# One language-model kernel on one core: key stage with transposed state, feature chunks of three heads, gathers straight into the kept array, value sums on TensorE

## The chip, the core and the metric

The kernel runs on one core of a Trainium2 chip. The engines are PE (TensorE, matmuls; PEld are its weight loads), DVE (VectorE), ACT (ScalarE), POOL (GpSimd) and SP (SyncE), each with its own queue of instructions; they wait for one another through semaphores. TensorE's clock is granted by the chip, as 1.00 (2.4 GHz) or 0.50 (1.2 GHz). The metric is the device time of one execution in microseconds. Before the change three runs took 498.87, 499.52 and 500.82 us.

## What is computed

The reference has three parts, each added to or fed by the hidden state `h` (8 x 512 tokens, width 192, fp32):

```python
basin = basin_coords[token_ids]                      # 64 coordinates a token
emb = einsum('bsk,dk->bsd', basin, proj_w)
h = emb / sqrt(mean(emb*emb) + 1e-8) * norm_w

x = layernorm(h)
q, k, v = (x @ W_qkv).reshape(B, N, 3, H, hd)        # 12 heads of 16
# 44 random features a head; stab: for q the row's maximum, for k the maximum of all
f(u) = (exp(u' @ proj.T - |u|^2/8 - stab) + 1e-4) / sqrt(44)
kv   = einsum('bhnm,bhnd->bhmd', f(k), v);  ksum = f(k).sum(n)
z    = 1 / einsum('bhnm,bhm->bhn', f(q), ksum)
h = h + (einsum('bhnm,bhmd->bhnd', f(q), kv) * z) @ W_proj + b_proj

x = layernorm(h); p, e = max, argmax of softmax(x @ router_w)
h = h + p * (relu(x @ wi[e]) @ wo[e])                # top-1 of 8 experts, capacity 256
```

For a batch the sum over its 512 tokens of feature times value, per head a matrix of 44 x 16, and of the feature alone, 44 x 1, is the **state**: 528 features by 17 columns per head.

## The kernel before

A batch of 512 tokens is four tiles (`TPB`) of 128 tokens on the partitions. After a start (weights folded into products, the first gathers; until about 33 us) there are three stages.

**Key stage**, eight steps of one batch each (`step_a` on every engine). POOL gathers the 64 coordinates of a batch's tokens with four indirect DMAs (L417), two batches ahead, into one of two `basin` buffers, after it has copied the indices into `idx_b` (L413). DVE splits them into two fp32r parts (`split_basin`, L779 and L780), PE transposes them (`basin_t`, L1188), ACT copies the result to `bt`. From `bt` PE makes the key scores (`key_scores`, weights `kd`, L1182 and L1183 as the two parts of a sum), the keys and values (`qkv`) and, for the batch ahead, `embed`: `h` and a quadratic form `quad`, copied out of PSUM by ACT (L572, L573, one tile at a time, the next embed waits for it). `stats` on DVE multiplies `quad` with `basin` (L791) and reduces it; POOL raises the sums to the power -1/2 (L425), which gives `scales`. DVE reduces the scores' maximum per row (`rmax`, L879), scales it to `nmax` (L882), and ACT takes the exponential of the scores into `ek` (L618). When the four tiles are through, the batch's minimum of `nmax` goes over PE (L1288), DVE (`gmin`, L851) and PE again (`spread_max`, L1201) to all partitions; DVE then forms `dmax`, `kq` and `farg`, ACT the factors (L590), and POOL the weighted values `vp` (`weigh_values`, L447). ACT (`keep`, L579) copies each gathered batch into `basin_all` for the stage that follows.

The state of a batch is made on PE (`state`, L1215) a step later: in each tile five chunks (`CH`) of 128 features are the weights (`ek`), and six heads' 102 columns of `vp` (`HW`, with `W0` the first head of a chunk) are moved past them; 20 matmuls a batch, 128 x 102 in PSUM for each chunk. Two tiles stand at the end of the step behind the batch, two in the step after that, at `j` = 0 and 1. DVE's `keep_s` (L845) takes it out of PSUM and masks the columns of heads that a feature doesn't belong to. The plain sums of the values (the constant 1e-4 of the features) are formed on POOL (L440, L442) over the four tiles and then by one matmul against ones (`sum_values`, L1206); ACT copies them to `ev_flat` (L585).

**Attend stage**, eight steps of one batch each (`step_b`, 17.4 us each, 145 to 283 us). PE makes the query scores, their features transposed (`features`, L1326 to L1328, the same five chunks), and `attend` (L1342): per tile five matmuls, the weights a chunk of features of 128 tokens, moved past them the chunk's 102 columns of `kv`, which is the scaled state (ACT L654) plus the constant part (POOL `spread` L490 and `add_constant` L499). DVE divides by the sums, and projection, layernorm and routing of the batch follow; POOL sends the rows into the experts' slots.

**Expert stage**, 39 tiles of 128 slots (299 to 480 us), PE at L1428, L1439, L1443 and L1466.

The order on each engine is the order of the code: `steps_of` runs a step function over the batches, the first and last ones unrolled, and each hand-written `wait_ge` releases what follows. POOL's queue in a key step is, in order: the value sums of the batch before, the index copy, two gathers, `weigh_values`, two gathers, the power. SP loads the late expert weights after the last state and after the last `keep`.

## Time and profile before

| | |
|---|---|
| median of three runs | 499.52 us |
| profiled execution | 496.1 us, its span 494.3 us |
| granted clock, mean | 0.961 |
| PE busy | 425.2 us, 86% of the span |
| DVE, ACT, POOL busy | 238.9, 192.3, 207.0 us |
| state matmuls (L1215) | 320 records, 38.7 us busy |
| attend matmuls (L1342) | 320 records in the trace, 42.2 us busy |

The span runs from the first to the last instruction of the core. A matmul of fp32 operands stands in the trace as two records, so 20 matmuls are 40 records. Records overlap: the duration of one is longer than the distance between the starts of two, and it is that distance, the pitch, that says what a row of matmuls costs. A row of the timeline gathers neighbouring records of one kind, with their number behind the x; in brackets stands the idle time of the engine ahead of it and what ended it. "PEclk" in the windows is the share of full clock that was granted in that stretch.

### The profile page before, as it was taken

What the parts mean: (1) busy time and instruction counts of PE and PEld (TensorE: products, weight loads), DVE (VectorE), ACT (ScalarE), POOL (GpSimd) and SP (SyncE); (2) the same over time, 40 slices, a digit from 0 to 9 for tenths busy, and PEclk for the clock granted to TensorE, in tenths of its full rate; (3) what the DMA queues carried; (4) which work ended last, traced back from release to release, by engine and by line L of the source; (5) the groups of instructions that cost most, each with busy time, mean ns of one, the idle gap of its engine ahead of it and who ended that gap; (6) DMA issues with size and microseconds to landing.
All of it is one profiled execution on the core that took longest, in us unless ns stands there. A gap on an engine that the chain in (4) does not pass through costs nothing. (4 is left out here: it accounts for less than half of the span.)

```text
span 494.3 us, 10473 instructions
## 1 busy us (share of the span) xinstructions
PE 425.2 (86%) x3122; PEld 388.8 (79%) x3123; DVE 238.9 (48%) x773; ACT 192.3 (39%) x460; POOL 207.0 (42%) x238
## 2 busy tenths in 40 slices
PE   0877888889799999999998814999999999999990
PEld 0866887878689888889886803999999999999980
DVE  1256666666555867877786371233233223322310
ACT  1146666666434343353334101333332333333320
POOL 6235667663424466584665440122222222222221
PEclk9987999999999999999999866999999999999996
DMA  8701111110019510001001731111111111111100
GB/s 182 95 3 12 12 9 11 11 13 0 1 45 286 150 36 32 3 34 35 9 27 37 216 102 43 29 41 32 36 44 33 49 49 46 36 49 49 41 21 0
DMA packets 30418, 24.17 MB, mean 49 GB/s; under 512 B 5046, under 2 KB 28522, under 8 KB 30393
## 3 DMA queue, kind: packets, MB, share of 16 engines
q1 hardware_dynamic: 25385, 15.90, 11.9%
q0 software_dynamic: 4432, 7.55, 7.0%
q10 hardware_dynamic: 576, 0.42, 0.3%
q8 instruction: 12, 0.20, 0.2%
q14 instruction: 13, 0.11, 0.1%
HBM read 15.80 MB, written 8.74 MB: 50 GB/s over the span
## 5 line engine op out<-in xcount | busy, mean ns | idle before, releaser
L553 POOL DMA_INDIRECT out<-ev_flat,oidx x39 | 45.0, 1155 | 144.3 <-DVE oidx L1124 138.1
L1466 PE MATMUL psum<-w_all,s_flat 128*128 x468 | 82.7, 327 | 0.8 <-DVE ev_flat L1129 0.8
L726 ACT ACTIVATE s_flat<-psum 128x384 f32<-128x384 f32 x78 | 34.0, 488 | 113.5 <-PE psum L1443 113.5
L1466 PEld LDWEIGHTS psum<-w_all,s_flat 128*128 128x128 f32 x468 | 75.1, 190 | 1.2 <-issue 1.1
L1129 DVE SCALAR_TENSOR_TENSOR ev_flat<-psum,ev_flat 128x192 f32<-128x192 f32 x39 | 16.3, 418 | 108.4 <-PE psum L1466 108.4
L1439 PE MATMUL psum<-ev_flat,s_flat 128*128 128x128 f32 x468 | 60.0, 279 | 1.5 <-ACT ev_flat L700 1.5
L1439 PEld LDWEIGHTS psum<-ev_flat,s_flat 128*128 128x128 f32 x468 | 58.4, 195 | 2.1 <-issue 2.1
L481 POOL DMA_INDIRECT slots<-row,slot x32 | 32.4, 1011 | 38.9 <-issue 35.6
L1342 PE MATMUL psum<-kv,features_sb 128*128 128x102 f32 x320 | 42.2, 287 | 4.6 <-POOL features_sb L523 4.6
L1342 PEld LDWEIGHTS psum<-kv,features_sb 128*128 128x128 f32 x320 | 39.0, 199 | 6.5 <-issue 3.4
L417 POOL DMA_INDIRECT basin<-in_L_tok_basin_coords,idx_b x32 | 31.6, 986 | 13.3 <-POOL idx_b L413 6.7
L1443 PE MATMUL psum<-ev_flat,s_flat 64*128 64x128 f32 x468 | 36.6, 289 | 0.0
L676 ACT ACTIVATE features_sb<-psum 128x512 f32<-128x512 f32 x40 | 24.0, 599 | 28.5 <-PE psum L1328 27.6
L914 DVE TENSOR_REDUCE smax<-psum 128x6 f32<-128x264 f32 x64 | 26.3, 430 | 14.0 <-PE psum L1183 13.1
L1443 PEld LDWEIGHTS psum<-ev_flat,s_flat 64*128 64x128 f32 x468 | 29.2, 187 | 4.8 <-issue 0.2
L1108 DVE COPY s_flat<-w_all 128x768 f32 x39 | 21.9, 560 | 17.3 <-issue 17.3
L425 POOL TENSOR_TENSOR scales<-pow_in,neg_half 128x8 f32<-128x8 f32 (+1 forms) x8 | 13.4, 1673 | 34.6 <-DVE pow_in L798 34.6
L1428 PE MATMUL psum<-cst,ev_flat 128*128 128x128 f32 x78 | 17.3, 304 | 11.8 <-DVE ev_flat L1101 11.8
L523 POOL TENSOR_SCALAR features_sb<-features_sb 128x1024 f32<-128x1024 f32 (+1 forms) x24 | 21.9, 911 | 12.8 <-ACT features_sb L676 8.0
L879 DVE TENSOR_REDUCE rmax<-psum 128x1 f32<-128x528 f32 x32 | 22.4, 700 | 8.9 <-PE psum L1183 8.7
L1364 PE MATMUL psum<-wp,at 97*128 97x200 f32 (+1 forms) x128 | 24.1, 332 | 0.0
L713 ACT ACTIVATE s_flat<-w_all 128x384 f32 x39 | 20.4, 523 | 7.8 <-issue 7.7
(213 smaller groups left out, 885.7 us busy)
## 6 DMA issues: line engine op xcount, KB each, us to landing
w_all<-in_L_ffn_wo SPq DMA_DIRECT2D x8, 576.0 KB, 8.4
ev_flat<-slots SPq DMA_DIRECT2D x39, 102.0 KB, 2.0
w_all<-in_L_ffn_wi SPq DMA_DIRECT2D x16, 192.0 KB, 3.3
w_all<-in_L_ffn_wi SPq DMA_DIRECT2D x16, 96.0 KB, 3.3
slots<-blank SPq DMA_DIRECT2D x1, 714.0 KB, 7.9
out<-ev_flat,oidx POOLq DMA_INDIRECT x39, 2.5
cst<-in_consts SPq DMA_DIRECT2D x1, 557.5 KB
basin<-in_L_tok_basin_coords,idx_b POOLq DMA_INDIRECT x32, 3.4
```

What stands on the lines that cost most here:

```text
L417: g.indirect_dma_start(out=basin[u][:, j, :], out_offset=None, in_=coords, in_offset=bass.IndirectOffsetOnAxis(ap=idx_b[u][:, j:j + 1], ax ...
L481: g.indirect_dma_start(out=slots, out_offset=bass.IndirectOffsetOnAxis(ap=slot[u][:, j:j + 1], axis=0), in_=row[u][:, j, :], in_offset=Non ...
L553: g.indirect_dma_start(out=out_rows, out_offset=bass.IndirectOffsetOnAxis(ap=oidx[u][:, 0:1], axis=0), in_=orow[u], in_offset=None, bounds ...
L676: a.activation(eq[:, i, :], bank(3 + (CH * u + i) % 2), ACT.Exp).then_inc(fe_r, 1)
L726: a.activation(hid[u % 2].rearrange("p (g r) n -> p r g n", r=2)[:, r], bank(hb[u % 2][r], DF // 2).rearrange("p (g n) -> p g n", n=P), AC ...
L879: link(v.tensor_reduce(rmax[u][:, j:j + 1], psum[:, q:q + 2, 0:HALF], AX.XY, ALU.max))
L914: v.tensor_reduce(smax[:, j, q * HW:(q + 1) * HW], psum[:, q, 0:HALF].rearrange("p (h m) -> p h m", m=M), AX.X, ALU.max).then_inc(smax_r, 1)
L1342: ins = mm(psum[:, (5, 2)[pair], c0:c0 + HW * VC], lhsT=eq[:, i, j * P:(j + 1) * P], rhs=kv[u][:, i * HW * VC:(i + 1) * HW * VC], start=jj ...
L1364: ins = mm(psum[:, (7, 5)[pair], jj * EXT:(jj + 1) * EXT], lhsT=at[pair][0:rows, (jj * 2 + k) * P:(jj * 2 + k + 1) * P], rhs=wp[0:rows, k, ...
L1439: mm(psum[:, hb[u][f % 2], f // 2 * P:(f // 2 + 1) * P], lhsT=wi_now[u][:, f * P:(f + 1) * P], rhs=xe[:, f % 2, :], start=f < 2, stop=Fals ...
L1443: ins = mm(psum[:, hb[u][f % 2], f // 2 * P:(f // 2 + 1) * P], lhsT=wi_now[u][r, DF + f // 2 * P:DF + (f // 2 + 1) * P], rhs=xe[r, 1 - f % ...
L1466: ins = mm(PS[:, 0:D], lhsT=hid[u % 2][:, f, :], rhs=wo_all[:, bass.ds(e, 1), f, :].rearrange("p e n -> p (e n)"), start=f == 0, stop=f == ...
```

## The change

The features are now cut into four groups of three heads (`NG`, `GH`): 132 features each (`GF`) against 51 columns (`GV`).

- **State.** The weights are 64 columns of `vp` (51 of a group and what stands behind them), the moving operand the group's 132 features; groups 0 and 2 write the lower 64 partitions of PSUM, 1 and 3 the upper: 16 matmuls a batch instead of 20. The result is transposed, so DVE copies it (`take_s`), PE turns it with three transposes (`flip_state`), and DVE masks and keeps it (`keep_s`, now two operations). Both late tiles stand at `j` = 1 now, the flip at `j` = 3.
- **Features and attend.** Chunks 0 to 3 hold the first 128 features of a group, chunk 4 the four groups' 16 left-over features (weights in `q4`, filled by `left_over` once). Attend moves 51 columns for chunks 0 to 3 and 4 x 17 for chunk 4. `kv` and the state kept have 272 columns instead of 510.
- **Gathers.** The indirect DMAs write into `basin_all` and read the indices from `idx` directly; `idx_b`, `basin`, ACT's `keep` and the waits on it are gone, SP's too.
- **Value sums.** Four matmuls add the tiles in PSUM; POOL's two additions are gone.
- **`h` and `quad`** are copied together, and POOL's key steps are unrolled.

```diff
             def gather(b, u, tiles=range(TPB)):
-                if tiles[0] == 0:
-                    g.tensor_copy(idx_b[u][:], idx[:, b, :]).then_inc(idxb_r, 1)
-                    pool.wait_ge(idxb_r, b + 1)
-                    settle(pool)
+                if tiles[0] == 0 and b >= 2:
+                    pool.wait_ge(gathered[u], b // 2 * (16 * TPB))
                 for j in tiles:
                     g.indirect_dma_start(
-                        out=basin[u][:, j, :], out_offset=None, in_=coords,
+                        out=basin_all[:, b, j, :], out_offset=None, in_=coords,
...
             def step_a(b, h, u):
-                if has(b, -1):
-                    sum_values(b - 1, 1 - u)
                 if has(b, 2):
-                    pool.wait_ge(quad_r, b + 1)
-                    pool.wait_ge(kept, b + 1)
                     gather(b + 2, u, (0, 1))
...
-                a.activation(h0[:, b, j, :], psum[:, 5, 0:EXT], ACT.Copy)
-                a.activation(quad[:, j].rearrange("p a d -> p (a d)"), psum[:, 5, EXT:EXT + P], ACT.Copy).then_inc(h0_r, 1)
+                a.activation(h0[:, b, j, :], psum[:, 5, 0:EXT + P], ACT.Copy).then_inc(h0_r, 1)
...
+            def take_s(b):
+                dve.wait_ge(s_r, b + 1)
+                by_group = PS[:, 0:2 * GF].rearrange("p (k f) -> p k f", k=2)
+                v.tensor_copy(s_t[:, 0:2 * P].rearrange("p (k f) -> p k f", k=2), by_group[:, :, 0:P])
+                for i in range(2):
+                    half = slice(i * (P // 2), (i + 1) * (P // 2))
+                    ins = v.tensor_copy(s_t[half, 2 * P:].rearrange("p (k i m) -> p k i m", k=2, i=2)[:, :, i, :],
+                                        by_group[half, :, P:GF])
+                ins.then_inc(st_ev, 1)
...
                     if j == 2 and has(b, -2):
+                        take_s(b - 2)
+                    if j == 3 and has(b, -2):
                         keep_s(b - 2)
...
-                mm(T[:, 0:D], lhsT=ones[:], rhs=vsum[:], start=True, stop=True).then_inc(vsm_r, 1)
+                for j in range(TPB):
+                    ins = mm(T[:, 0:D], lhsT=ones[:], rhs=val[u][:, j, :], start=j == 0, stop=j == TPB - 1)
...
-                    for i in range(CH):
-                        ins = mm(PS[:, i * HW * VC:(i + 1) * HW * VC], lhsT=ek[u][:, j, F0[i]:F0[i] + P],
-                                 rhs=vp[u][:, j * H + W0[i]:j * H + W0[i] + HW, :].rearrange("p h c -> p (h c)"),
+                    for n in range(NG):
+                        k, i = n // 2, n % 2
+                        c0 = j * H * VC + n * GV
+                        ins = mm(PS[i * (P // 2):(i + 1) * (P // 2), k * GF:(k + 1) * GF], lhsT=vp_flat[u][:, c0:c0 + P // 2],
+                                 rhs=ek[u][:, j, n * GF:(n + 1) * GF], start=k == 0 and j == 0, stop=k == 1 and j == TPB - 1,
...
+            def flip_state(b):
+                pe.wait_ge(st_ev, b + 1)
+                nc.tensor.transpose(PS[:, 0:P], s_t[:, 0:P], ident)
+                nc.tensor.transpose(PS[:, P:2 * P], s_t[:, P:2 * P], ident)
+                nc.tensor.transpose(PS[0:NG * LEFT, 2 * P:3 * P], s_t[:, 2 * P:], ident).then_inc(st_r, 1)
...
-                        c0 = jj * H * VC + W0[i] * VC
+                        where = psum[:, (5, 2)[pair], jj * H * VC:(jj + 1) * H * VC]
+                        where = (where[:, i * GV:(i + 1) * GV] if i < NG else
+                                 where.rearrange("p (g v) -> p g v", g=NG)[:, :, (GH - 1) * VC:GV])
...
-                                 rhs=kv[u][:, i * HW * VC:(i + 1) * HW * VC], start=jj == 0 and i == 0,
+                                 rhs=kv[u][:, i * GV:(i + 1) * GV if i < NG else N_S], start=jj == 0 and i == 0,
```

PE in a key step, from the second half of the tile `j` = 1 to the scores of `j` = 3, before (`bt` belongs to the batch, `vp` and `ek` or `features_sb` to the batch whose state is made):

```order
L1215 MATMUL psum<-vp_69,features_sb 128x102 x5
L1182 MATMUL psum<-f_h_hi,bt_62 128x328
L1183 MATMUL psum<-f_h_lo,bt_62 128x328
L1182 MATMUL psum<-f_qkv_hi,bt_61 128x384
L1183 MATMUL psum<-f_qkv_lo,bt_61 128x384
L1206 MATMUL psum<-vsum,ones 128x192
```

The same place after the change:

```order
L1230 MATMUL psum<-features_sb,vp_69 64x132 x8
L1193 MATMUL psum<-f_h_hi,bt_62 128x328
L1194 MATMUL psum<-f_h_lo,bt_62 128x328
L1193 MATMUL psum<-f_qkv_hi,bt_61 128x384
L1194 MATMUL psum<-f_qkv_lo,bt_61 128x384
L1218 MATMUL psum<-val_68,ones 128x192 x4
```

The late tiles of the state stand together here, eight matmuls of 64 x 132, where one of the two groups of five stood (the other stood ahead of the first `qkv` of the step); the value sum is four matmuls.

PE at the end of a key step, from the last `qkv` of the batch on, before:

```order
L1182 MATMUL psum<-f_h_hi,bt_62 128x328
L1183 MATMUL psum<-f_h_lo,bt_62 128x328
L1182 MATMUL psum<-f_qkv_hi,bt_61 128x384
L1183 MATMUL psum<-f_qkv_lo,bt_61 128x384
L1182 MATMUL psum<-f_kd_hi,bt_62 128x264
```

and, after the change:

```order
L1194 MATMUL psum<-f_h_lo,bt_62 128x328
L1239 MATMUL psum<-cst,s_t 128x128
L1240 MATMUL psum<-cst,s_t 128x128
L1241 MATMUL psum<-cst,s_t 16x128
L1193 MATMUL psum<-f_qkv_hi,bt_61 128x384
```

The three transposes of the flip stand between the last embed of the next batch and the last `qkv`.

PE in the attend stage, the attend block of one step, before:

```order
L1183 MATMUL psum<-f_qkv_lo,xt_72 128x192
L1342 MATMUL psum<-kv,features_sb 128x102 x20
L1352 MATMUL psum<-cst,attn 96x128 x4
L1318 MATMUL psum<-cst,sdh 24x128 x4
L1352 MATMUL psum<-cst,attn 96x128 x4
```

and, after the change:

```order
L1194 MATMUL psum<-f_qkv_lo,xt_75 128x192
L1370 MATMUL psum<-kv,features_sb 128x51 x4
L1370 MATMUL psum<-kv,features_sb 128x4x17
L1370 MATMUL psum<-kv,features_sb 128x51 x4
L1370 MATMUL psum<-kv,features_sb 128x4x17
L1370 MATMUL psum<-kv,features_sb 128x51 x4
L1370 MATMUL psum<-kv,features_sb 128x4x17
L1370 MATMUL psum<-kv,features_sb 128x51 x4
L1370 MATMUL psum<-kv,features_sb 128x4x17
L1380 MATMUL psum<-cst,attn 96x128 x4
```

The number of attend matmuls is the same, each moves fewer columns; nothing else moved here.

## Rows read from the trace of the kernel before

**Rows 1.** Windows: length; PE, PEld, DVE, ACT, POOL busy; clock, DMA share, GB/s.

```profile
82.20:94.70 12.50, 11.10 (x82) 10.04 (x83) 8.72 (x24) 8.61 (x24) 8.70 (x10) 1.00 0.12 11
...
178.80:196.20 17.40, 16.85 (x118) 15.06 (x116) 12.92 (x50) 6.96 (x13) 11.29 (x15) 1.00 0.07 25
...
299.00:480.00 181.00, 176.75 (x1470) 166.54 (x1470) 50.78 (x151) 62.87 (x154) 43.09 (x37) 0.98 0.14 40
```

**Rows 2.** Timeline of DVE in key steps: start, duration, line, operation.

```profile
57.74 0.21 DVE L882 TENSOR_SCALAR nmax<-rmax,scales 128x1 f32<-128x1 f32 x1 [0.29 <-DVE rmax L879]
...
103.82 0.69 DVE L791 TENSOR_TENSOR quad<-quad,basin 128x512 f32<-128x512 f32 x1 [1.65 <-ACT quad L573]
...
106.86 0.29 DVE L779 CAST split<-basin 128x256 fp32r<-128x256 f32 x1 [1.16 <-DMA basin<-in_L_tok_basin_coords,idx_b]
...
108.45 0.21 DVE L882 TENSOR_SCALAR nmax<-rmax,scales 128x1 f32<-128x1 f32 x1
...
120.59 0.21 DVE L882 TENSOR_SCALAR nmax<-rmax,scales 128x1 f32<-128x1 f32 x1
```

**Rows 3.** Timeline of PE in the key step from 95.31.

```profile
95.88 1.26 PE L1215 MATMUL psum<-vp,ek 128*128 128x102 f32 x10
96.91 0.42 PE L1182 MATMUL psum<-f_qkv_hi,bt 128*128 128x384 f32 x1
...
99.90 0.49 PE L1206 MATMUL psum<-vsum,ones 128*128 128x192 f32 x2
...
100.34 0.28 PE L1183 MATMUL psum<-f_kd_lo,bt 128*128 128x264 f32 x1
...
102.59 0.42 PE L1182 MATMUL psum<-f_h_hi,bt 128*128 128x328 f32 x1 [0.68 <-ACT quad L573]
```

**Rows 4.** Timeline of POOL in the same step.

```profile
94.91 0.99 POOL L440 TENSOR_TENSOR vsum<-val 128x384 f32<-128x384 f32 x1
95.98 0.59 POOL L442 TENSOR_TENSOR vsum<-vsum 128x192 f32<-128x192 f32 x1
...
97.53 1.04 POOL L417 DMA_INDIRECT basin<-in_L_tok_basin_coords,idx_b  x1 [0.82 <-POOL idx_b L413]
...
105.78 1.68 POOL L425 TENSOR_TENSOR scales<-pow_in,neg_half 128x8 f32<-128x8 f32 x1 [1.98 <-DVE pow_in L798]
```

**Rows 5.** Timeline of PE, state of the last batch.

```profile
139.04 4.61 PE L1215 MATMUL psum<-vp,ek 128*128 128x102 f32 x40
143.48 0.60 PE L1318 MATMUL psum<-cst,sdh 128*24 128x128 f32 x4
```

**Rows 6.** Chain that ended last, expert stage: start, us, what.

```profile
317.37 1.34 PE psum L1439 x12
318.71 0.87 PE psum L1443 x12
```

**Rows 7.** Timeline of ACT in the key step from 95.31.

```profile
97.63 0.42 ACT L624 ACTIVATE ksq<-psum,scales 128x192 f32<-128x192 f32 x1 [0.77 <-PE psum L1183]
...
98.38 0.34 ACT L572 ACTIVATE h<-psum 128x200 f32<-128x200 f32 x1
...
98.76 0.81 ACT L618 ACTIVATE ek<-psum,nmax,scales 128x528 f32<-128x528 f32 x1
```

**Rows 8.** Windows for L1215 alone, last key step: length; PE, PEld busy; clock, DMA.

```profile
120.60:145.30 24.70, 11.86 (x100) 11.68 (x100) 1.00 0.00 1
```

**Rows 9.** Timeline of PE in the attend step from 178.80.

```profile
187.65 0.39 PE L1372 MATMUL psum<-cnt,cst 128*128 128x8 f32 x2
...
188.11 3.57 PE L1342 MATMUL psum<-kv,features_sb 128*128 128x102 f32 x30
```

**Rows 10.** Timeline of PE at the attends of the last step.

```profile
273.17 1.33 PE L1342 MATMUL psum<-kv,features_sb 128*128 128x102 f32 x10 [3.02 <-POOL features_sb L523]
...
274.73 5.20 PE L1342 MATMUL psum<-kv,features_sb 128*128 128x102 f32 x30
```

**Rows 11.** Windows as in rows 1, inside those attends.

```profile
275.00:276.00 1.00, 1.00 (x8) 1.00 (x8) 0.69 (x6) 0.00 (x0) 0.00 (x0) 0.57 0.90 248
```

More of the change, by code:

```diff
@@ L73, in constants @@
     for i in range(CH):
-        for f in range(P):
-            feat = F0[i] + f
+        for f in range(P if i < NG else NG * LEFT):
+            head = i * GH + f // M if i < NG else f // LEFT * GH + GH - 1
             for part in range(2):
-                c[part * H + feat // M, C_IND + i * P + f] = -1.0
-            if i < CH - 1 or feat >= F0[3] + P:
-                if 0 <= feat // M - W0[i] < HW:
-                    c[f, C_MASK + i * HW + feat // M - W0[i]] = 1.0
+                c[part * H + head, C_IND + i * P + f] = -1.0
+    for f in range(P):
+        c[f, C_MASK + f // M] = 1.0
+    for f in range(NG * LEFT):
+        c[f, C_M4 + f // LEFT] = 1.0
     for p in range(KC):
@@ L170, in lm_tower @@
         idx = sb("idx", [P, NB, TPB], U32)
-        idx_b = [sb(f"idx_b{u}", [P, TPB], U32) for u in range(2)]
-        basin = [sb(f"basin{u}", [P, TPB, DB]) for u in range(2)]
         basin_all = sb("basin_all", [P, NB, TPB, DB])
@@ L186, in lm_tower @@
         val = [early(f"val{u}", [P, TPB, D]) for u in range(2)]
-        vsum2 = sb("vsum2", [P, 2, D])
-        vsum = sb("vsum", [P, D])
-        vp = [early(f"vp{u}", [P, TPB * H, VC]) for u in range(2)]
+        vp_flat = [early(f"vp{u}", [P, TPB * H * VC + 16]) for u in range(2)]
+        vp = [m[:, 0:TPB * H * VC].rearrange("p (g v) -> p g v", v=VC) for m in vp_flat]
+        s_t = early("s_t", [P, 2 * P + NG * LEFT])
+        q4 = {part: early(f"q4_{part}", [P, P], F32R, "B") for part in ("hi", "lo")}
         nmin = sb("nmin", [P, 1])
@@ L218, in lm_tower @@
         eq = features_sb[:, 0:CH * SEQ].rearrange("p (c n) -> p c n", c=CH)
-        kv = [sb(f"kv{u}", [P, CH * HW * VC]) for u in range(2)]
+        kv = [sb(f"kv{u}", [P, N_S]) for u in range(2)]
         zr = sb("zr", [P, 2, 2 * H])
@@ L429, in _ @@
             gather(1, 1)
+            for u in range(2):
+                g.memset(vp_flat[u][:, TPB * H * VC:], 0.0).then_inc(pool_const, 1)
+            g.memset(s_t[:, 2 * P:], 0.0).then_inc(pool_const, 1)
+            g.memset(s_all[:, :, NG * GV:], 0.0).then_inc(pool_const, 1)
+            pool.wait_ge(pool_const, 13)
             power(0)
@@ L463, in step_a @@
                     power(b + 1)
-            steps_of(pool, NB, step_a, ahead=2)
+            for b in range(NB):
+                step_a(b, b // 2, b % 2)
             def scaled(b, u):
@@ L499, in add_constant @@
                 g.tensor_tensor(kv[u][:], kv[u][:], ev[u], ALU.add).then_inc(kvb_r, 1)
-            pool.wait_ge(kept, NB)
+            for u in range(2):
+                pool.wait_ge(gathered[u], 16 * TPB * NB // 2)
             pool.wait_ge(scale_r, NB)
             scaled(0, 0)
-            sum_values(NB - 1, (NB - 1) % 2)
             weigh_values(NB - 1, (NB - 1) % 2)
@@ L898, in step_a @@
                 batch_max(b)
+                if isinstance(b, int) and b == 1:
+                    left_over()
                 end(b, LINKS_A0, LINKS_A)
@@ L935, in _ @@
             factor_arg(NB - 1)
+            take_s(NB - 2)
             keep_s(NB - 2)
@@ L943, in _ @@
             split_x(1, 1)
+            take_s(NB - 1)
             keep_s(NB - 1)
@@ L1007, in row_sums @@
                     j = 2 * pair + jj
-                    v.scalar_tensor_tensor(out=row[u][:, j, 0:EXT], in0=h0[:, b, j, :], scalar=scales[:, b, j:j + 1],
+                    v.scalar_tensor_tensor(out=row[u][:, j, 0:EXT], in0=h0[:, b, j, 0:EXT], scalar=scales[:, b, j:j + 1],
                                            in1=psum[:, (7, 5)[pair], jj * EXT:(jj + 1) * EXT], op0=ALU.mult, op1=ALU.add
@@ L1266, in step_a @@
                         key_scores(b, u, j + 1)
-                    if j < 2 and has(b, -2):
-                        state(b - 2, u, (2 + j,))
+                    if j == 1 and has(b, -2):
+                        state(b - 2, u, (2, 3))
+                    if j == 3 and has(b, -2):
+                        flip_state(b - 2)
                     if j in (1, 2) and has(b, 1):
@@ L1325, in features @@
                 dst = bank(3 + (CH * u + i) % 2)
[L1326 to L1327 removed]
+                hi, lo = ((f["qd"][:, i * GF:i * GF + P] for f in (f_hi, f_lo)) if i < NG else (q4["hi"], q4["lo"]))
+                mm(dst, lhsT=hi, rhs=xt[u], start=True, stop=False)
+                mm(dst, lhsT=lo, rhs=xt[u], start=False, stop=False)
                 mm(dst, lhsT=ind[:, i * P:(i + 1) * P], rhs=sdt, start=False, stop=True).then_inc(fm_r, 1)
@@ L1383, in _ @@
                 queries(0, 0, j)
-            sum_values(NB - 1)
+                if j == 0:
+                    flip_state(NB - 2)
+            sum_values(NB - 1, (NB - 1) % 2)
             state(NB - 1, (NB - 1) % 2, range(TPB))
@@ L1388, in _ @@
             x_t(1, 1)
+            flip_state(NB - 1)
             pe.wait_ge(s_free, NB + 1)
```

103 lines of the change are left out of this document (51 added, 52 removed).

## The prediction

> **What bounds the kernel now.** I read the windows by stage first. A key step at 82.20 lasts 12.5 us with PE busy for 11.10, DVE 8.72, ACT 8.61, POOL 8.70: PE is the fullest engine, not a full one, so single waits matter. An attend step at 178.80 has PE busy for 16.85 of 17.40 us. The expert stage from 299.00 has 176.75 of 181.00; the change does not touch it. The full clock is granted in both steps [rows 1]. So a microsecond of PE work or of clock in the attend stage counts almost whole; in the key stage the order of waits decides.
>
> A key step I measure from the first `nmax` of a batch to that of the next: 57.74 to 120.59 is five steps, 12.57 each. The row that splits a step is `quad`, where `stats` begins: 103.82 here, with `nmax` at 108.45, 4.63 later [rows 2]. Over the five steps the two parts average 8.37 and 4.20.
>
> In the first part PE runs key scores, `qkv`, embeds and state; at its end it waits 0.68 us for ACT's copy of `quad` (102.59) [rows 3], and `stats` follows the last copy. In the second part DVE waits 1.16 us for a gather (106.86) before it can split, reduce the next `rmax` and form `nmax` [rows 2]. That gather is late since POOL first sums values (0.99 and 0.59 us), then copies the indices and waits 0.82 for its own copy [rows 4].
>
> The median of the three runs is 499.52; the profiled execution took 496.1, its span 494.3. I sum against 496.1 and add 3.4 at the end.
>
> **Key stage, gathers and sums.** Without the two sums and the index copy POOL begins its first gather 2.6 us earlier (97.53 − 94.91) [rows 4], so all four transfers land over 2 us earlier, and DVE's wait, 1.16 in this step, goes [rows 2]. What is late next is `scales`: POOL's power starts at 105.78, 1.96 us after `quad`, and takes 1.68 [rows 4]; `nmax` needs it. With its release that is 3.8 to 3.85 us after `quad`, against 4.20 now: **−0.35** per step. A power that slips costs this whole gain, no more: POOL has nothing else due there.
>
> `sum_values` becomes four matmuls instead of one, each two records. From the start of its two records of 192 columns (99.90) to the second record of the key scores behind them (100.34) pass 0.44 us [rows 3]; less 0.12 for one record of key scores that is 0.32 for the two, 0.16 each. Six more records are **+0.96** of PE per step.
>
> **Key stage, state.** Before: 20 matmuls per batch, 40 records, 139.04 to 143.48, 0.111 each, 4.44 [rows 5]. After: 16 matmuls whose weights are 64 columns of values, alternating between the two column halves, with 132 moving features. No row shows such a pair. The nearest is the expert stage's L1443, whose 64-row halves alternate: 12 records 0.87 us, against 1.34 for 12 full ones of L1439 [rows 6]. From both sides: halves side by side, 32 records at 0.0725 = 2.32 (at twice the rate 1.8); one after the other, 32 at 0.111 = 3.55. I take 2.3, the row of alternating halves. The Trainium skill, page "TensorEngine Tiling (Array Packing)", section "Key Properties", says that different tiles load and multiply in parallel, but that changing the tiling mode drains the engine; its section "Theoretical Speedup" gives up to 2x for a dimension of at most 64. By the 2x a batch would take 1.8 us; the L1443 row reaches 1.5x of a full tile with such a switch in each group.
>
> In the first part of a step, half of the state (twice 10 records, 95.88 to 96.91, 2 × 1.03 = 2.06 us [rows 3]) becomes 16 in one piece, 1.16. With the sums that is −0.90 + 0.96, nothing. But the piece ahead of the first `qkv` goes, so ACT gets its first values 1.0 us earlier, where it now idles 0.77 at 97.63 [rows 7], and ACT is whom PE waits for at the end of this part; I count half of it, −0.45. The copies of `h` and `quad` take 0.38 together (98.38 to 98.76, where `exp` follows) [rows 7]; merged they save one start, an estimated 0.05: four of them −0.2. Against this `take_s` (256 columns and two small pieces) and a `keep_s` of 204 and 68 columns stand on DVE in place of one operation of 510 columns; `quad`, of 512, took 0.69 [rows 2], so I put them at 0.6 and 0.5. The second waits for `flip_state`, three transposes, 0.33 on PE, behind the last embed, and queued behind it are `nmin` and `stats`: +0.25. Sum of the first part **−0.4**. The late half of the state falls from 2.2 (20 at 0.111) to 1.16 beside the power: hidden.
>
> Per step −0.75, five steps **−3.75**. Steps 0 and 1 have no state or little, and gain nothing from the wait; step 1 has the sums and four small DVE copies on top: **+0.1**. In the window from 120.60 to 145.30 100 state records stand [rows 8]: 80 at 0.0725 are 5.8 instead of 11.1, −5.3; two sums +1.9, two flips +0.7: −2.7 of PE work. Where PE waits there for DVE and ACT anyway, a part is hidden; I put it at a quarter: **−2.0**. Key stage together **−5.6**, with −8 if halves run at twice the rate and every wait goes, and about 0 to −1 if halves don't overlap (the 1.2 us per batch come back).
>
> The three-head chunks give POOL and ACT smaller `kv` and spread work; PE idles only 0.55 us in the step [rows 1], so shorter helpers win at most that; I count nothing, since that idle time is not theirs alone. Startup memsets on POOL lie beside weight loading: nothing.
>
> **Attend stage.** It keeps 20 matmuls per step, 40 records, but each moves 51 columns (one in five 4x17) instead of 102. Does a narrower record finish sooner? A record with 128 columns of weights steps at 0.1135 us with 102 moving columns (30 in 3.57 less the last one's tail) and at 0.115 with 8 (four from 187.65 to 188.11) [rows 9]: it is bound by the weights, and narrower records save nothing. Bound from both sides: 0.
>
> What changes is that the array streams for half of the time in a stretch of 4.5 us in which it streamed for most of it. From the 192-column records (0.1625) a column costs 0.00085 us: 102 columns fill 0.087 of a record's 0.1135, 51 fill 0.043. And the trace shows what a lack of work does to the clock: after 3.02 us without a matmul (up to 273.17) and 2 us of attends the granted clock of the microsecond from 275 is 0.57, a fall from 2.4 to 1.2 GHz just behind its start, with PE busy throughout [rows 11]; 30 attend records took 5.20 us [rows 10] instead of 3.57 [rows 9], **+1.65** for one low stretch. So the fall came while PE was busy, on account of what lay before. If half-empty attends look to the chip as a partly idle stretch does, it falls in each step's attends. The least cost is one low stretch, 1.65; if the clock also stays low over what comes behind the attends, two, 3.3. I take 2.3 to 2.5: eight steps 8 × 2.5 = 20, less the 1.65 that the last step pays already: **+18**. Ends: six steps at 1.65 less one = +8; eight at 3.3 = +25.
>
> **Sum:** 496.1 − 5.6 + 18 = 508.5, plus 3.4: **512**.
>
> **The rivals.** (a) *The clock stays and the halves overlap*: faster. Place: attends. Every busy stretch of the attend step now keeps 1.0 [rows 1], even across the 8-column prefix records at 187.65 [rows 9]; what fell was always preceded by idle time [rows 10]. Then 496.1 − 5.6 + 3.4 = 494, from 491 to 497. It decides up to about two falls: 5.6 / 2.5 = 2.2 is the point where gain and loss are equal. The Trainium skill, page "TensorE: Matmul & The Clock Gate", section "Why this matters for your kernels", asks for no idle gaps between bursts so that throughput does not drop; here the attends follow one another without one. By that rule the clock would stay and the time would be 494; the rows at 275, where it dropped in the middle of busy matmuls, agree with it too, since a gap lay ahead. (b) *The clock falls in a few steps*, where a wait happens to lie just ahead of the attends (3.02 at 273.17 [rows 10]): two to four times 2.5 on 494, 499, from 495 to 502. (c) *The clock stays, the halves don't overlap*: key stage −0.5, 499, from 497 to 501. For it: no row has two column halves. Against: the 0.65 of [rows 6]. (d) *The change doesn't do what it says*: `scales` or `stats` turn out later and take the −0.75 per step; this ends inside (c).
>
> **Chances.** Forecast, falls in most attend steps: 0.55, its own range 502 to 521. (a) 0.25, (b) 0.12, (c) with (d) 0.08. It is not surer since no row shows a fall without idle time ahead. The range over the cases: 492 to 520. A measurement of this kernel can tell 0.5%, 2.5 us, from no change. Below 497.0 lie (a) and a little of (b): 0.28; from 497.0 to 502.0 most of (b) and (c): 0.16; above: 0.56.
>
> **What would show it.** Right: in the windows of the attend stage a granted clock under 1.00 in most steps, attend records at 0.16 or more in places, and step periods of 19 to 20 us against 17.4. State records at 0.07; DVE's `split` without a DMA wait; `quad` to `nmax` 3.8 us; the state of the last batch over 5 to 6 us before 143.48 [rows 5]. Wrong: a clock of 1.00 through the attends (then 494), state records at 0.11 (then the key stage gains nothing), or a `stats` that waits longer than now for `keep_s`.

## The result and the profile after

In one comparison the kernel before took 500.17 us (median of 4 runs, 498.87 to 501.18) and the changed one 514.33 (median of 4, 513.48 to 520.25). The ratio is 1.032, 95% interval 1.027 to 1.038: slower by 14.2 us in the medians. The profiled execution took 514.68 us, its span is 512.9, the mean granted clock 0.907 against 0.961.

The page of the changed kernel, the slices of the granted clock, of PE and the group of the attend matmuls (L1370 is what L1342 was):

```profile
PE   0877888888799999999999860899999999999991
...
PEclk9978998898999897797887865899999999999997
...
L1370 PE MATMUL psum<-kv,features_sb 128*128 128x51 f32 (+1 forms) x320 | 49.5, 318 | 3.7 <-POOL features_sb L516 3.7
```

From the 14th slice to the 23rd, most of the attend stage, the granted clock is mostly 7 or 8 where it stood at 9, with PE at 9 tenths in all but the last of them. The attend matmuls move about half of the columns and take 49.5 us instead of 42.2.

The steps by windows: five steps of the key stage from first `nmax` to first `nmax`, and the attend stage from the second step's features on, where a window runs from one start of the features to the next, and the second step, 162.65 to 181.30, is cut in two (columns as in [rows 1], to whose two steps they answer):

```profile
58.70:71.13 12.43, 9.99 (x83) 8.60 (x82) 8.76 (x28) 8.10 (x20) 7.08 (x7) 1.00 0.14 13
71.13:83.69 12.56, 10.13 (x81) 8.72 (x80) 8.72 (x27) 8.07 (x19) 7.16 (x6) 0.97 0.14 12
83.69:97.19 13.50, 11.50 (x85) 10.30 (x84) 8.88 (x28) 7.94 (x19) 7.29 (x7) 0.88 0.12 10
97.19:110.37 13.18, 11.36 (x86) 10.16 (x85) 8.83 (x27) 7.95 (x19) 7.16 (x6) 0.90 0.12 10
110.37:122.34 11.97, 10.52 (x83) 8.68 (x81) 7.93 (x26) 7.99 (x19) 3.19 (x2) 1.00 0.00 1
...
162.65:174.00 11.35, 10.85 (x74) 9.54 (x72) 9.24 (x38) 4.21 (x8) 5.29 (x8) 1.00 0.57 168
174.00:181.30 7.30, 7.30 (x46) 6.92 (x45) 3.86 (x12) 2.66 (x5) 4.41 (x5) 0.77 0.13 43
181.30:201.60 20.30, 19.80 (x117) 18.11 (x116) 12.88 (x50) 6.86 (x13) 10.80 (x14) 0.83 0.08 27
...
262.46:282.21 19.75, 19.15 (x114) 17.70 (x112) 11.81 (x46) 6.27 (x12) 9.49 (x12) 0.83 0.07 23
```

Two things stand here. The settled attend steps last 20.3 us at a mean clock of 0.83 where 17.4 at 1.00 stood. And the key steps, which were to be shorter, are hardly shorter at full clock (the first and the last of the five take 12.43 and 11.97, against 12.40 and 12.14 for the same steps of the kernel before) and 13.2 to 13.5 us long where the clock falls in them.

By stage, from the two profiled executions: the first features start at 146.57 against 145.32, +1.25; from there to the last step's features 135.64 us against 120.52, +15.1; the rest to the end of the span 230.7 against 228.5, +2.2. Together +18.6, the difference of the spans. The two executions already differ by 1.05 us where the key stage begins: the first `quad` starts at 30.60 against 29.55. The variants below, with the changed kernel's startup, have it between 28.81 and 30.73, so this microsecond is no cost of the change that can be told from chance.

The attends of one settled step, timeline of PE of the changed kernel, for [rows 9]:

```profile
208.43 1.09 PE L1370 MATMUL psum<-kv,features_sb 128*128 128x51 f32 x8
209.85 0.44 PE L1370 MATMUL psum<-kv,features_sb 128*128 128x68 f32 x2 [0.33 <-POOL features_sb L516]
210.46 0.39 PE L1400 MATMUL psum<-cnt,cst 128*128 128x8 f32 x2 [0.17 <-DVE cnt L979]
...
210.93 5.19 PE L1370 MATMUL psum<-kv,features_sb 128*128 128x51 f32 x30
215.91 1.06 PE L1380 MATMUL psum<-cst,attn 128*96 128x128 f32 x4
```

Eight narrow records at full clock take 1.09 us, as many wide ones take 1.14 (shown below, with wide attends): narrower is hardly faster, as the prediction had it. The thirty that follow take 5.19 instead of 3.57, and the clock is still low behind them: four transposes of L1380 take 1.06 instead of 0.60.

A key step at full clock, timelines of PE and DVE of the changed kernel, for [rows 2, 3]:

```profile
59.32 0.44 PE L1193 MATMUL psum<-f_qkv_hi,bt 128*128 128x384 f32 x1 [0.43 <-DVE nbatch L872]
...
60.66 1.12 PE L1230 MATMUL psum<-features_sb,vp 128*64 128x132 f32 x16
61.71 0.42 PE L1193 MATMUL psum<-f_h_hi,bt 128*128 128x328 f32 x1
...
62.47 1.46 PE L1218 MATMUL psum<-val,ones 128*128 128x192 f32 x8
63.63 0.42 PE L1193 MATMUL psum<-f_kd_hi,bt 128*128 128x264 f32 x1
...
70.06 0.38 PE L1212 MATMUL psum<-gmin,ones 1*128 1x1 f32 x2 [1.54 <-DVE gmin L856]
```

```profile
66.58 0.37 DVE L839 TENSOR_TENSOR s_flat<-psum,cst 128x204 f32 x1 [1.06 <-PE psum L1241]
...
67.11 0.69 DVE L773 TENSOR_TENSOR quad<-h,basin_all 128x512 f32 x1
...
69.06 0.29 DVE L761 CAST split<-basin_all 128x256 fp32r x1
...
71.13 0.21 DVE L888 TENSOR_SCALAR nmax<-rmax,scales 128x1 f32<-128x1 f32 x1 [0.51 <-POOL scales L425]
```

The state's 16 records take 1.05 us (60.66 to 61.71), 0.066 each: a record costs a little less than one of the row halves of [rows 6]. The four sum matmuls take 1.16 (62.47 to 63.63). `split` no longer waits for a gather; `nmax` waits for `scales` instead. PE waits 0.43 for `nbatch` where half of the state used to stand (0.22 in the next step, then not at all), DVE waits for the flip, and PE waits 1.54 us for `gmin` at the step's end (1.44 to 1.69 in the next three), where the kernel before waited 0.6 to 1.2 (0.63 at 69.40, 1.21 at 107.86).

### The profile page after: what moved, and what is told of

It is laid out like the page before. It is cut to its first block, busy times and chain, and to the rows that moved or that the text cites. A ratio compares the mean times of both kernels' runs of the same rounds, so it can differ in the third digit from the quotient of the medians.

```text
span 512.9 us, 10413 instructions
## 1 busy us (share of the span) xinstructions
PE 443.3 (86%) x3130; PEld 403.0 (79%) x3131; DVE 241.3 (47%) x810; ACT 187.9 (37%) x420; POOL 185.2 (36%) x210
## 4 chain that ended last, share of the span: by engine, by line
PE 77%; DVE 9%; issue 4%; ACT 3%; DMA 3%; POOL 2%; SPq 1%; DVEq 0%; POOLq 0%; ACTq 0%
PE psum L1497 15%; PE psum L1470 11%; PE psum L1370 8%; PE psum L1474 7%; PE psum L1193 6%; PE psum L1392 5%; PE psum L1194 4%; PE psum L1459 3%; PE psum L1380 2%; PE psum L1230 2%; PE psum L1218 2%; PE psum L1352 2%; PE psum L1353 2%; PE psum L1354 2%; ACT h L565 1%
## 5 line engine op out<-in xcount | busy, mean ns | idle before, releaser
L546 POOL DMA_INDIRECT out<-ev_flat,oidx x39 | 43.4, 1114 | 146.5 <-DVE oidx L1135 140.4
L1370 PE MATMUL psum<-kv,features_sb 128*128 128x51 f32 (+1 forms) x320 | 49.5, 318 | 3.7 <-POOL features_sb L516 3.7
L1370 PEld LDWEIGHTS psum<-kv,features_sb 128*128 128x128 f32 x320 | 46.5, 231 | 5.3 <-POOL features_sb L516 2.6
L417 POOL DMA_INDIRECT basin_all<-in_L_tok_basin_coords,idx x32 | 31.1, 973 | 9.8 <-issue 7.8
L425 POOL TENSOR_TENSOR scales<-pow_in,neg_half 128x8 f32<-128x8 f32 x8 | 13.8, 1721 | 49.5 <-DVE pow_in L781 49.5
L1392 PE MATMUL psum<-wp,at 97*128 97x200 f32 (+1 forms) x128 | 29.4, 384 | 0.0
L1459 PE MATMUL psum<-cst,ev_flat 128*128 128x128 f32 x78 | 17.3, 304 | 11.7 <-DVE ev_flat L1112 11.7
L1392 PEld LDWEIGHTS psum<-wp,at 97*128 97x128 f32 (+1 forms) x128 | 27.3, 236 | 0.1
```

The source lines that it names most:

```text
L417: g.indirect_dma_start(out=basin_all[:, b, j, :], out_offset=None, in_=coords, in_offset=bass.IndirectOffsetOnAxis(ap=idx[:, b, j:j + 1], ...
L546: g.indirect_dma_start(out=out_rows, out_offset=bass.IndirectOffsetOnAxis(ap=oidx[u][:, 0:1], axis=0), in_=orow[u], in_offset=None, bounds ...
L1370: ins = mm(where, lhsT=eq[:, i, j * P:(j + 1) * P], rhs=kv[u][:, i * GV:(i + 1) * GV if i < NG else N_S], start=jj == 0 and i == 0, stop=j ...
L1392: ins = mm(psum[:, (7, 5)[pair], jj * EXT:(jj + 1) * EXT], lhsT=at[pair][0:rows, (jj * 2 + k) * P:(jj * 2 + k + 1) * P], rhs=wp[0:rows, k, ...
L1459: ins = nc.tensor.transpose(T[:, k * P:(k + 1) * P], xn[:, k * (D - P):k * (D - P) + P], ident)
```

## The experiments

The experiments were measured in three groups, each beside its own runs of the kernel before on the same chip (medians 498.75, 499.66 and 500.10 us). Between groups the ratios are compared, within one the medians.

**Are narrow attends enough?** The kernel before, with one change:

```diff
-                        ins = mm(psum[:, (5, 2)[pair], c0:c0 + HW * VC], lhsT=eq[:, i, j * P:(j + 1) * P],
-                                 rhs=kv[u][:, i * HW * VC:(i + 1) * HW * VC], start=...
+                        off = (0, 51, 34, 51, 0)[i]
+                        ins = mm(psum[:, (5, 2)[pair], c0 + off:c0 + off + 51], lhsT=eq[:, i, j * P:(j + 1) * P],
+                                 rhs=kv[u][:, i * HW * VC + off:i * HW * VC + off + 51], start=...
```

> The kernel before, of which one thing is changed: each attend matmul moves 51 of its chunk's 102 columns, so half of the heads of each chunk are left out of the attention. Theory 1 (the clock falls because the array streams for less of the time in the attends): the granted clock goes under 1.00 once in each attend step, step periods of 20 us against 17.4, total 513 to 517. Theory 2 (what falls is a matter of the change's new chunks, layout or waits, and narrower matmuls alone cost nothing): periods of 17.4, clock 1.00 in the attends, 499 to 501.

Measured: 515.18 us against 498.75, ratio 1.033 (1.029 to 1.038). Windows of three of its attend steps:

```profile
160.85:179.50 18.65, 18.13 (x117) 16.47 (x116) 12.78 (x49) 7.19 (x13) 10.21 (x14) 0.91 0.33 101
179.50:199.81 20.31, 19.79 (x117) 18.11 (x116) 13.11 (x50) 7.08 (x13) 12.07 (x15) 0.83 0.08 27
199.81:220.13 20.32, 19.80 (x117) 18.11 (x116) 12.91 (x50) 7.07 (x13) 11.18 (x14) 0.83 0.06 21
```

The same step lengths and clock within 0.02, in a kernel that has none of the change's layout, waits or key stage. (It leaves half of the heads of each chunk out of the attention.) The narrow moving side alone costs the kernel 16 us. Theory 1.

**And the reverse:** the changed kernel with 102 columns moved again.

```diff
+                        if i < NG:
+                            c0 = (5, 2)[pair] * 512 + jj * H * VC + i * GV
+                            gap = (5, 2)[pair] * 512 + 2 * H * VC - c0
+                            where = psum.rearrange("p k n -> p (k n)")[:, c0:c0 + 2 * gap].rearrange("p (r n) -> p r n", r=2)[:, :, 0:GV]
...
-                                 rhs=kv[u][:, i * GV:(i + 1) * GV if i < NG else N_S], ...
+                                 rhs=kv[u][:, i * GV:(i + 2) * GV if i < NG else N_S], ...
```

> The kernel after, in which the matmuls of chunks 0 to 3 in attend move 102 columns again: 51 go where they went, the other 51 to unused columns of the PSUM bank. The result is the same, the number of matmuls and their weights too. Theory 1 (streaming share of the attends): clock 1.00 in attends, periods 17.4, 8 x 2.1 less, total 499 to 501, with the small key-stage differences left. Theory 2 (new layout or waits): periods stay at 20.3, total 513 to 516.

Measured: 497.87 us against 498.75, ratio 0.998 (0.995 to 1.002), so the loss of 3.2% is gone by doing more. Five key steps (four shown) and an attend step, and the attends in that step by the timeline of PE:

```profile
57.52:69.96 12.44, 10.00 (x83) 8.60 (x82) 8.77 (x28) 8.12 (x20) 7.09 (x7) 1.00 0.12 13
69.96:84.04 14.08, 11.65 (x84) 10.01 (x83) 8.80 (x27) 8.19 (x19) 7.15 (x6) 0.88 0.11 11
84.04:97.97 13.93, 11.77 (x85) 10.27 (x85) 8.89 (x27) 8.11 (x20) 7.29 (x7) 0.88 0.11 9
...
111.46:124.73 13.27, 11.82 (x83) 10.11 (x81) 8.11 (x25) 8.04 (x19) 3.18 (x2) 0.87 0.00 1
...
201.62:218.98 17.36, 16.79 (x117) 15.04 (x116) 12.90 (x50) 6.76 (x13) 10.13 (x14) 1.00 0.07 24
```

```profile
208.45 1.14 PE L1374 MATMUL psum<-kv,features_sb 128*128 128x102 f32 x8
...
210.95 3.54 PE L1374 MATMUL psum<-kv,features_sb 128*128 128x102 f32 x30
```

The attends hold 1.00, the last ones too (276.88 to 282.00), which follow a wait of 2.27 us. But in the key stage, whose code is the changed kernel's, the clock fell in each of the four steps from 69.96 on here, and only twice between 71 and 110 us there: where a fall comes differs between executions of the same code. Against the same steps at full clock (12.55, 12.47, 12.11 and 11.97 us, in the next experiment) each costs 1.3 to 1.5 us here, 1.0 to 1.1 there. That is the second cause, which the prediction had not seen.

**What makes the clock fall in the key stage?** With wide attends, four matmuls whose result is not used, ahead of the wait for `gmin`:

```diff
                 if has(b, -1):
+                    for r in range(4):
+                        mm(psum[:, 5, EXT + P:512], lhsT=ident, rhs=cst[:, 0:512 - EXT - P], start=True, stop=True)
                     spread_max(b - 1)
```

> As the one with wide attends, with four idle-time matmuls (8 records, about 1.25 us, their result is not used) on PE where a key step waits 1.5 us for gmin. Theory A (the clock falls of the key stage come from this wait together with the lighter state, and each costs 1.0 to 1.3 us): the granted clock stays 1.00 from 60 us to the end of the key stage, 5 falls of w1 less, total 4 to 6 us less. Theory B (they come from elsewhere): the falls stay, the time is the same or up to 1 us longer.

Measured: 492.82 us against 499.66, ratio 0.985 (0.981 to 0.989). Its timeline of PE, and its key steps (by windows):

```profile
79.45 0.27 PE L1315 MATMUL psum<-cst,nmin 128*1 128x128 f32 x1
79.80 1.49 PE L1283 MATMUL psum<-cst 128*128 128x184 f32 x8
81.40 0.38 PE L1212 MATMUL psum<-gmin,ones 1*128 1x1 f32 x2
```

```profile
69.84:82.39 12.55, 11.62 (x92) 9.93 (x91) 8.71 (x27) 8.09 (x19) 7.16 (x6) 1.00 0.13 12
82.39:94.86 12.47, 11.56 (x93) 10.00 (x93) 8.70 (x28) 8.21 (x20) 7.31 (x7) 1.00 0.14 11
...
106.97:118.94 11.97, 11.58 (x91) 9.83 (x89) 7.92 (x26) 7.99 (x19) 3.19 (x2) 1.00 0.01 2
```

The wait is filled, the clock is 1.00 from 45 us to the end of the key stage, and the ratio falls by 1.3%, 5 to 6.5 us. That is theory A as far as the wait goes. The first features start at 141.65 us against 150.39 with wide attends alone, 8.7 earlier; 3.3 of this is lost behind the last features (230.2 us against 226.9), where the clock fell in the last attends here and not there.

The other half of theory A, that the lighter state has a part in it, has less to stand on. The kernel before waits there too, 0.6 to 1.2 us a step, behind 2.2 us of state instead of 1.05, and kept its clock. The variant below whose state goes by halves in turn has 1.55 us of state and waits of 1.0 to 1.2 us, no longer than those of the kernel before, and the clock fell in two of its five steps:

```profile
70.84:85.41 14.57, 12.65 (x84) 11.14 (x83) 8.80 (x28) 8.20 (x19) 7.16 (x6) 0.88 0.12 11
```

So a longer wait than the kernel before has is not needed, and the lighter work ahead of it is what is left. How much is due to the state no run shows: this variant differs from wide attends alone only in it and had two such steps instead of four, but the changed kernel, with 1.05 us of state, had two as well. Nor does the filler settle the whole stage: in all five kernels with it the settled key steps hold 1.00, but in two (the narrow attends in the best key stage, and the state in pieces) the clock fell once behind them, to a mean of 0.93 and 0.80 over the last 24 to 26 us before the first features.

**Where is the state's gain?** Wide attends, value sums on POOL again, now behind its gathers, and one matmul at the step's end:

```diff
                     gather(b + 2, u, (2, 3))
+                if has(b, -1):
+                    pool_sum(b - 1, 1 - u)
...
-                for j in range(TPB):
-                    ins = mm(T[:, 0:D], lhsT=ones[:], rhs=val[u][:, j, :], start=j == 0, stop=j == TPB - 1)
+                mm(T[:, 0:D], lhsT=ones[:], rhs=vsum[:], start=True, stop=True).then_inc(vsm_r, 1)
```

> As the one with wide attends, and the value sums are formed by POOL again, behind the gathers and ahead of the power, with one matmul at the end of the step. Theory A (the four sum matmuls, 0.96 us more, stand on the path that paces the first part of a key step and take the state's gain back): key steps shorter by 0.7 to 1.0 us, 5 us less in all. Theory B (ACT and the power pace the step): under 0.3 us a step, within 1.5 us in all.

Measured: 492.57 us against 498.75, ratio 0.989 (0.984 to 0.993), 5.3 us under wide attends alone. The clock has its hand in this, both ways: the key stage has one fall instead of six (first features at 138.55, 11.8 us earlier), but the last attends run at a clock of 0.55 instead of 1.00, and the rest behind the last features is 5.8 us longer. So the length at full clock decides, from its timeline of DVE:

```profile
80.44 0.21 DVE L902 TENSOR_SCALAR nmax<-rmax,scales 128x1 f32<-128x1 f32 x1 [0.37 <-POOL scales L427]
...
88.04 1.06 DVE L787 TENSOR_TENSOR quad<-h,basin_all 128x512 f32 x1
```

From `nmax` to `quad` 7.60 us, 7.4 to 7.7 in all five steps (7.50 on average), against 8.41 (58.70 to 67.11) in the changed kernel and 8.39 on average with the wait filled. The four sum matmuls stood on the path with 0.9 us a step and took back what the state gave. `quad` to `nmax` is 0.14 longer in return, so that a step is 0.75 us shorter (11.57 against 12.32).

**The flip ahead of the last embed,** with wide attends, alone and on top of the sums on POOL:

```diff
-                    if j == 3 and has(b, -2):
+                    if j == 2 and has(b, -2):
                         flip_state(b - 2)
                     if j in (0, 2) and has(b, 1):
                         embed(b + 1, 1 - u, j + j // 2)
```

> As the one with wide attends, and PE flips the state ahead of the last embed of a key step, where it waits for ACT, instead of behind it. Theory A (stats is late by the kept state, which waits for the flip): quad starts 0.3 to 0.5 us earlier after the first nmax, each of six key steps shorter by that, 2 us less in all. Theory B (stats waits for ACT's last copy of h and quad anyway): no change, within 0.5 us.

Measured: 495.99 us, ratio 0.996 (0.993 to 0.999), 1.9 under wide attends alone. That is no proof for theory A: this profile has two falls in the key stage, the other one six. Its steps at full clock go from `nmax` to `quad` in 8.34, 8.28 and 8.03 us, against 8.41, 8.43 and 8.29 for the same steps of the changed kernel: 0.1 to 0.3 shorter, less than the 0.3 to 0.5 of theory A.

> Wide attends, value sums on POOL and the flip ahead of the last embed, together. If sums and flip cost the key step separately, this is 1 to 2 us under the one with POOL's sums alone (492.6): 491. If the flip hides behind ACT once the sums are gone, the same within 0.5 us.

Measured: 491.88 us, ratio 0.984 (0.980 to 0.988). The median is 0.7 us under that with POOL's sums alone, and the intervals of the ratios overlap, so the times don't tell whether the flip adds anything. Three falls in the key stage; its steps at full clock take 7.60, 7.52 and 7.13 from `nmax` to `quad`, against 7.67, 7.60 and 7.39 for the same steps without the early flip. In the second of these steps `quad` waits for ACT. Timeline of DVE in this kernel:

```profile
87.64 0.37 DVE L853 TENSOR_TENSOR s_flat<-psum,cst 128x204 f32 x1 [0.18 <-PE psum L1253]
...
89.05 1.11 DVE L787 TENSOR_TENSOR quad<-h,basin_all 128x512 f32 x1 [0.85 <-ACT h L579]
```

So the early flip is worth 0.1 us in most steps and 0.3 at best, with the sums in PE's row or without; behind it the copy of `h` and `quad` is next.

**Both, with the key stage's clock held** by the four unused matmuls:

> The same with the four unused matmuls ahead of spread_max too. Where the clock holds in the key stage already, they bring nothing but 0 to 0.3 us per step (0 to +2 us); where it falls in steps of the other one, 1 us less for each fall.

Measured: 490.70 us against 499.66, ratio 0.980 (0.976 to 0.984). The clock is 1.00 from 46 us to 262, where the last attends follow. The first features start at 137.9 us, 7.4 earlier than in the kernel before. A gain of the size that the prediction had promised, 5.6 us, is reached here, in another kernel than the one that it was promised for; and a part of the 7.4 is the clock between 44.65 and 57.74 us, 0.80 in the kernel before.

**Do the column halves overlap, or are their weights only smaller?** With wide attends, the matmuls of one half first, then those of the other (`for i in range(2): for j in tiles: for k in range(2)`):

> As the one with wide attends, but the state's matmuls of a piece go first all to the lower column half, then all to the upper, instead of alternating. If alternating halves overlap, a record of state goes from 0.066 us to 0.11, 0.7 us more per piece of 16 records. If a record is shorter because it loads 64 columns of weights instead of 128, it stays at 0.066.

One run took 501.18 us; the pitch is read from its timeline of PE:

```profile
81.41 1.62 PE L1231 MATMUL psum<-features_sb,vp 128*64 128x132 f32 x16
82.96 0.27 PE L1314 MATMUL psum<-cst,nmin 128*1 128x128 f32 x1
```

16 records in 1.55 us, 0.097 each, against 0.066 when the halves alternate and 0.111 for full tiles. So most of the gain, 0.031 of 0.045 a record, comes with the alternation, and 0.014 remains without it. The expected 0.11 was a little high.

**The piece ahead of `qkv`,** on the version with sums on POOL, early flip and filled wait, the state's two late tiles apart again:

> The same version with wide attends, but the state's two late tiles stand apart again, one ahead of the first qkv of a key step and one in the next quarter. The prediction gave 0.45 us per step to this move. If it was right, the first part of a step (nmax to quad) is 0.4 to 0.5 longer, 3 us in all. If the piece only fills the wait for nbatch that PE has there now, it costs 0.2 or less per step, within 1.5 us.

Measured: 490.73 us against 500.10, ratio 0.984 (0.978 to 0.990); in its five steps, all at full clock, 7.3 to 7.7 us from `nmax` to `quad`, against 7.2 to 7.8 in the version that it departs from (490.70 us). Timeline of PE in it:

```profile
68.58 0.67 PE L1242 MATMUL psum<-ek,vp 128*64 128x132 f32 x8
69.18 0.44 PE L1207 MATMUL psum<-f_qkv_hi,bt 128*128 128x384 f32 x1
```

The 0.6 us of the piece stand where PE otherwise waits for `nbatch`, though only 0.21 us in two of the five steps. Moving it was worth nothing that can be measured.

**Narrow attends in the best key stage,** to see whether the loss depends on how the steps lie:

> The version with sums on POOL, early flip and key-stage filler, but with the change's own narrow attends (51 columns) in place of the wide ones. If the loss of the attend stage is independent of what the key stage does, the attend stage falls once a step again and this is 15 to 17 us slower than the wide one (490.7): 506 to 508. If it depends on how the attends lie in time, which the other key stage has shifted, the number of falls is another and the loss anywhere between 0 and 17.

Measured: 507.13 us against 500.10, ratio 1.016 (1.011 to 1.022), 3.7% above the same with wide attends, 16 to 18 us. The first features start over 9 us earlier than in the changed kernel (137.09), the clock falls in the attend steps none the less, and they settle at 20.3 us and a clock of 0.83 again.

**The last attends,** which wait 3.0 us for POOL in the kernel before [rows 10] and 2.28 in the version with both and the filled wait. Six unused matmuls ahead of them, in that version:

```diff
+                if not more:
+                    for r in range(6):
+                        mm(psum[:, 0, 0:256], lhsT=ident, rhs=cst[:, 0:256], start=True, stop=True)
                 attend(b, u, 0)
```

> The same version, with six unused matmuls (about 2.6 us) on PE ahead of the attends of the last step, where it waits 3.0 us for POOL. If the fall at the last attends comes from that wait, the clock stays 1.00 there and 1.6 to 3 us go; if it comes from what follows (the routing tail has little for PE), nothing changes or the tail begins later by 0 to 0.3 us.

Measured: 487.35 us against 500.10, ratio 0.975 (0.971 to 0.978). Timeline of PE:

```profile
260.17 2.75 PE L1454 MATMUL psum<-cst 128*128 128x256 f32 x12
262.75 1.23 PE L1388 MATMUL psum<-kv,features_sb 128*128 128x102 f32 x10
...
264.23 3.54 PE L1388 MATMUL psum<-kv,features_sb 128*128 128x102 f32 x30
```

Without the filler the ten records took 2.34 us and the thirty 5.41, at half the clock; 3.0 us together. The totals agree with that (487.17 to 487.95 us with it, 489.10 to 491.38 without), but the intervals of the two ratios just overlap. And it is one profile against one: of the other wide variants, wide attends alone kept 1.00 there with no filler, behind 2.27 us of wait. This version, the changed kernel with wide attends, sums on POOL, early flip and both fillers, beats both kernels: 12.8 us under the one before.

## Why the prediction was right, and where it was not

The total, 514.3 against a forecast of 512 and a likeliest range of 502 to 521, is right, and so is its main reason. But of the two terms of the sum one came close, +18 against 17.3, and the other was plainly wrong, −5.6 against +1.25.

- **Attend stage, clock: right.** It falls in each step from the second on, by narrow moving sides alone (515.2 for the kernel before with them, 497.9 for the changed one without them). Rival (a), the clock stays, would have given 494 and is refuted: in the settled step the waits ahead of the thirty records were 0.33 and 0.17 us, and the clock fell; wide attends kept it with waits of 0.28 and 0.17 in the same places. The Trainium skill, page "TensorE: Matmul & The Clock Gate", section "Why this matters for your kernels", advises against long idle gaps between bursts of matmuls, so that throughput does not drop; these attends have no long gap, and it dropped, so keeping gaps short was not enough here.
- **Its size: near, in part by luck.** The prediction put 2.3 to 2.5 us to each of eight falling steps and 18 in all. Five settled steps cost 2.8 each (20.18 on average against 17.41), one 1.3, the first nothing, and 2.2 came behind the last features: 17.3. The step was taken too cheap, and too many of them were counted.
- **Narrower records cost as much: right,** 1.09 us for eight against 1.14.
- **Gathers: right in kind.** `split` waits for no DMA, `scales` is next, as forecast. `quad` to `nmax` is 3.93 us on average of the five steps, not 3.85, as POOL's power takes up to 1.81 us against 1.68: −0.27 per step, not −0.35.
- **State: right and better.** 0.066 per record where 0.0725 was taken; the last batch takes 1.95 us instead of 4.44. Rival (c) falls.
- **The first part of a key step: the step that failed.** "Sum of the first part −0.4" was 0.0 at full clock (8.41, 8.43 and 8.29, against 8.29, 8.37 and 8.35 for the same steps before). The term that was wrong is the −0.45 for the piece ahead of the first `qkv`: PE waits for `nbatch` there in two of the five steps (0.43 and 0.22 us), and putting the piece back made no difference, in the version with the sums on POOL (no run puts it back in the changed kernel itself). With it gone, the sums' +0.96 stood bare against the state's −0.9, as the run with sums on POOL showed.
- **What was left out: the clock of the key stage.** The prediction weighed the clock only for the attends. The clock fell in the key steps as well: twice from 58.70 to 122.34 and once behind it, 1 us and more each. Filling the wait for `gmin` took these falls away; that the lighter state has a part in them is likely and not shown by itself. How "key stage −5.6" became +1.25 can be told with the filled wait and wide attends, the same key stage at full clock, whose first features start at 141.65, −3.7 against the kernel before. Its five steps take 61.60 us against 62.85, −0.25 each: the gathers' term alone, without the −0.4. So of the 6.9 us between forecast and profile, 2.1 are the first part, 3.6 the clock from 58.70 on, 0.4 the gathers, and the rest, nearly 1 us, lies ahead of 58.70, where the profiled execution began the stage later.
- **The end of the key stage: −0.5 instead of −2.0** (122.34 to 146.57, 24.23 us, against 24.73), one of the falls included. At full clock it is as forecast: 22.71 us with the filled wait and wide attends, −2.0. Another wait stands there now, timeline of PE of the changed kernel:

```profile
145.71 0.27 PE L1241 MATMUL psum<-cst,s_t 128*16 128x128 f32 x1
146.57 0.50 PE L1352 MATMUL psum<-xt,f_qd_hi 128*128 128x512 f32 x1 [0.59 <-DVE s_flat L843]
```

  The first features wait for DVE to keep the state of the last batch, behind the flip; in the kernel before they waited 0.81 us for ACT at this place. With the filled wait the 0.58 us stand there too, so they are not what was missing.
- **Startup: "nothing" was not quite.** The first `rmax` waits 0.76 us for POOL's memsets (34.52, `ev_flat` L440), and `quad` to `nmax` of batch 0 is 4.66 us instead of 4.10, in the changed kernel and in some of its variants.

So a miss of 6.9 us in the key stage left only 2.3 in the total. The 3.4 us added for the medians made up for half of it (the profiled execution of the changed kernel, 514.68, lay at its median, so there was nothing to add), and 0.7 came from the attend stage. That the total is so near is luck; that it lies above 502 is not.

## What to carry to other kernels

A matmul bound by its weight load costs the same with half of the moving columns, but it can cost the clock, as it did here: before you narrow the moving side of a long row of matmuls, look for what else PE does around them, and if nothing, widen it into unused PSUM columns or leave it wide. The same holds for any change that takes work off PE around a fixed wait: read the granted clock of each step after it, since the saved microsecond may be lost to a slower clock. And where work moves onto the engine that paces a step (here the value sums), it takes its full price from what the change saves on that same engine.

## What the runs showed of the hardware

- Doing more made the kernel faster three times: moving 102 columns instead of 51 (−3.4% in the ratio), eight unused records ahead of a wait of 1.5 us in each key step (−1.3%), twelve ahead of the last attends (−0.5%, the last one within the intervals).
- The attend stage with narrow matmuls settles into equal steps of 20.3 us at a mean clock of 0.83, in three kernels with different key stages.
- Matmuls with 64 columns of weights that alternate between the column halves of the array stepped at 0.066 us, the same in turn by half at 0.097, full tiles at 0.111.
- In the key stage, behind 60 us, the number of falls differs from profile to profile: three in the changed kernel, six with wide attends, where the key stage's code is the same, two with the early flip, one with the sums on POOL, three with both. The first two differ by 3.8 us at the first features.
- Waits of the same length went with a kept clock in one kernel and with falls in another: with 2.2 us of state ahead of waits of 0.6 to 1.2 us the settled key steps kept 1.00, with 1.55 us of state and waits of 1.0 to 1.2 us two of five fell.
